# A feed-forward block and attention as one program: attention's weights and first rows prepared inside the feed-forward block

## The chip, the cores and the metric

The kernel runs on one core of a Trainium2 chip. The metric is device time in microseconds (us). The kernel before takes 1075.17 us, the median of three runs (1073.84 to 1076.18).

A core has five engines with one instruction stream each: TensorE (PE) multiplies matrices, VectorE (DVE) and ScalarE (ACT) work element by element, GpSimd (POOL) does the same and issues indirect DMAs, SyncE (SP) issues DMAs. They wait for each other on semaphores only. SBUF is the on-chip memory of 128 partitions; PSUM, eight banks of 128x512 floats, takes TensorE's results.

## The reference

The input is x of 8 x 256 rows of 256 numbers, float32: 2048 rows. A "macaron" block computes

```
x = x + 0.5 * FFN(layernorm(x))
x = x + attention(layernorm(x))
x = x + 0.5 * FFN(layernorm(x))
```

Both FFNs have the same weights. An FFN is the sum of two parts:

- *routed experts*: a router (256x8) picks the two best of 8 experts for each row, with softmax weights over the two. Each expert has room for 640 rows. It computes `(silu(gate) * up) @ w_down` with `gate_up = rows @ w_up_gate` (256x352) and w_down 176x256. Its rows are gathered back, weighted and added.
- *shared MLP*: the same form for every row, with 256x1408 and 704x256.

Attention has 16 heads of 128:

```
q = (x @ Wq + bq)   k = (x @ Wk + bk)   v = (x @ Wv + bv)        # 256 x 2048 each
logits = q @ k.T / sqrt(128) + mask                              # causal, 256 x 256 per batch and head
out = softmax(logits) @ v ;  return out @ Wo + bo                # 2048 x 256
```

## The kernel before, in words

**Products.** The hardware multiplies a rounded form of float32 here. Each operand is split into a rounded high part and the rounded rest, its low part, and each product is three: high by high, low by high, high by low (`matmul3`, L41 to L43). So each weight and each intermediate that TensorE reads costs one rounding (mostly on ScalarE) and one subtraction (mostly on VectorE, `sub_rounded`, L59; for weights often GpSimd).

**Rows.** The running x stays in SBUF as 16 tiles of 128 rows. Four tiles are a chunk (512 rows, two batches of attention). Layer norm (class `LayerNorm`, L138) is done chunk by chunk: VectorE computes moments, GpSimd the inverse root by a power (L175 is VectorE's subtraction and scaling), TensorE transposes, ScalarE and VectorE split the transposed rows.

**Three calls.** `macaron` calls `ffn_block` ("f1_"), clears the semaphores, and calls `attention_block` ("at_") and `ffn_block` ("f2_"). Each call opens a `Block` of its own, so a barrier of all engines stands between two of them, and each allocates its own tensors.

**FFN.** Each engine's function is written by hand in the order in which the engine works: row preparation, router and scatter to a buffer in DRAM; then a loop over 8 experts, interleaved with the first half of the shared MLP; then the second half in twelve *late slots* (`late_slot`, slots 0 to 11, six for each of the chunks 2 and 3). In a slot TensorE computes an up product of the shared MLP and the down product of two slots before, ScalarE a silu and a rounding, VectorE the product (L377) and the low part. GpSimd meanwhile issues 32 gathers (L527), two for each of the 16 tiles, of the experts' results; there are 8 buffers for them, so from the 17th gather on GpSimd waits until VectorE has added an older pair of tiles. VectorE does these additions (`combine`, L820) in slots 5 to 11, two tiles each, and the last pair after the slots; the additions of chunk c stand behind that chunk's sum of the shared MLP (L389).

**Attention before its loop.** SyncE loads the query weights in four quarters into two buffers, and the first group's keys, values and output weights. ScalarE and VectorE split quarters 0 and 1, ScalarE and GpSimd quarters 2 and 3. Rows 0 to 1023 are normalised by VectorE, then transposed and split; keys of the first head and eight tiles of queries follow; among the latter VectorE normalises chunks 2 and 3.

**Attention's loop.** Four groups of four heads, four pairs of batches: 64 (head, pair) *steps*, in rounds of eight. A step's work for one pair (512 rows) is on TensorE: scores of this step (12 products of 128 and 256 columns, for each batch the upper 128 queries against 128 keys and the lower 128 against 256), transposes of the softmax weights of the step before, keys for the next, output products of two steps before, weights by values of one before. VectorE takes the masked row maxima from PSUM (L1380: it adds the causal mask, scales, writes the result and reduces in one custom instruction), ScalarE exponentiates (L1282), VectorE takes reciprocals (L1387), ScalarE and GpSimd scale (L1204). In some steps value products or query products are added. The values need the rows of a pair at constant addresses, so SyncE copies them from `XT` to `XV` (`load_pair`, two DMAs) once per pair. GpSimd splits the next group's weights in a group's last four steps. Raw values have a buffer RV, raw output weights a buffer RO.

A `wait_ge(sem, n)` at an engine holds everything behind it on that engine until the semaphore is n or more.

## Time and profile before

| | before |
|---|---|
| median of three runs | 1075.17 us |
| profiled execution | 1076.35 us |
| its span, first to last instruction | 1074.6 us |
| mean granted clock of TensorE | 0.969 of full |
| TensorE busy | 983.5 us, 92% |
| VectorE, ScalarE, GpSimd busy | 685.3, 590.8, 380.7 us |
| first FFN, attention, second FFN | 0 to 228, 228 to 852, 852 to 1075 us |

A timeline row gives the start of an instruction, how long it takes, the line and operation with its output and inputs, and in brackets the time the engine was idle before it, with the engine and tile that released it. A row may stand for several instructions (xN). In a row of a stretch, PE's entry is its busy time, and PEclk the mean clock granted to TensorE, where 1.00 is 2.4 GHz.

### The profile page before, as it was taken

How to read it: one execution, taken by the hardware profiler on the slowest of the kernel's cores; microseconds unless marked ns; L12 is line 12 of the kernel's file. 1: busy time of each engine (PE TensorE's matmuls, PEld its weight loads, DVE VectorE, ACT ScalarE, POOL GpSimd, SP SyncE). 2: the span in 40 equal slices, each digit the busy share in tenths (PEclk: the TensorE clock that was granted, in tenths of full speed). 3: DMA queues.
4: the chain of work that ended last, by engine and by line, in shares of the span. 5: the costliest groups of instructions: out<-in, count | busy, mean ns of one | idle time of the engine just before them, and what ended most of it. 6: DMA issues, size and time to landing. Idle time of an engine off the chain costs nothing. (4 is left out here: it accounts for less than half of the span.)

```text
span 1074.6 us, 21831 instructions
## 1 busy us (share of the span) xinstructions
PE 983.5 (92%) x6737; PEld 900.6 (84%) x6737; DVE 685.3 (64%) x1865; ACT 590.8 (55%) x1465; POOL 380.7 (35%) x407
## 2 busy tenths in 40 slices
PE   5998999946999999999999999999999689799996
PEld 4877998836899999999999999899999578799885
DVE  7854553778666666676676666666766596455456
ACT  4344674233765765666666657656666343466531
POOL 4672234735621241211233112412111247432275
PEclk9998999978999999999999999999999899899998
DMA  9424662353110121011111101100110222356434
GB/s 305 134 100 132 192 170 84 93 153 96 42 41 1 41 74 57 8 39 39 59 39 39 39 0 39 59 31 8 39 40 1 56 66 98 107 175 185 123 88 148
DMA packets 84467, 87.07 MB, mean 81 GB/s; under 512 B 15632, under 2 KB 70080, under 8 KB 84416
## 3 DMA queue, kind: packets, MB, share of 16 engines
q1 hardware_dynamic: 67776, 59.17, 17.9%
q0 software_dynamic: 6144, 16.79, 4.9%
q10 hardware_dynamic: 10496, 10.49, 2.8%
q8 instruction: 26, 0.43, 0.2%
q14 instruction: 25, 0.20, 0.1%
HBM read 43.43 MB, written 26.21 MB: 65 GB/s over the span
## 5 line engine op out<-in xcount | busy, mean ns | idle before, releaser
L1204 POOL TENSOR_SCALAR at_weights<-at_weights,at_rsum 128x128 f32<-128x128 f32 (+1 forms) x128 | 96.7, 766 | 429.6 <-DVE at_rsum L1387 429.6
L1282 ACT ACTIVATE at_weights<-at_weights,at_neg_max 128x128 f32<-128x128 f32 (+1 forms) x256 | 113.7, 451 | 1.5 <-DVE at_neg_max L1380 1.5
L1391 DVE SCALAR_TENSOR_TENSOR at_headT_lo<-ps,at_bias,at_headT_hi 128x512 fp32r<-128x512 f32 x64 | 48.1, 751 | 87.1 <-ACT at_headT_hi L1305 87.1
L362 ACT ACTIVATE f_silu<-ps 128x512 f32<-128x512 f32 (+1 forms) x48 | 28.8, 599 | 116.3 <-PE ps L43 116.3
L41 PE MATMUL ps<-at_xT_hi,at_wq_hi 128*128 (+1 forms) x256 | 75.3, 294 | 12.9 <-DVE at_k_lo L1391 7.2
L527 POOL DMA_INDIRECT f_gathered<-expert_out,f_gather_ix_all x64 | 72.4, 1131 | 36.3 <-issue 18.3
L1277 ACT ACTIVATE at_weightsT_hi<-ps 128x384 fp32r<-128x384 f32 x128 | 55.9, 490 | 45.3 <-PE ps L1559 45.2
L1380 DVE CUSTOM_DVE_ANT_0 at_weights<-ps,causal 128x128 f32<-128x128 f32 (+1 forms) x256 | 76.1, 354 | 2.6 <-PE ps L43 2.3
L1299 ACT ACTIVATE at_q_hi<-at_q_full 128x512 fp32r<-128x512 f32 x64 | 43.1, 674 | 58.2 <-DVE at_q_full L1400 58.2
L1391 DVE SCALAR_TENSOR_TENSOR at_k_lo<-ps,at_bias,at_k_hi 128x512 fp32r<-128x512 f32 x64 | 48.1, 751 | 42.1 <-ACT at_k_hi L1294 42.1
L41 PE MATMUL ps<-at_k_hi,at_q_hi 128*128 128x128 f32 (+1 forms) x256 | 73.8, 288 | 0.9 <-DVE at_q_lo L59 0.9
L41 PE MATMUL ps<-at_wo_hi,at_headT_hi 128*128 128x256 f32 x256 | 72.6, 284 | 2.2 <-DVE at_headT_lo L1391 2.2
L42 PE MATMUL ps<-at_xT_lo,at_wq_hi 128*128 (+1 forms) x256 | 74.1, 290 | 0.0
L43 PE MATMUL ps<-at_xT_hi,at_wq_lo 128*128 (+1 forms) x256 | 74.1, 289 | 0.0
L41 PE MATMUL ps<-f_xT_hi,f_sh_up_hi 128*128 128x512 f32 x176 | 71.8, 408 | 2.2 <-DVE f_prod L377 1.3
L784 DVE TENSOR_TENSOR f_prod<-f_silu,ps 128x320 f32<-128x320 f32 x64 | 31.3, 489 | 65.5 <-PE ps L43 40.4
L501 POOL DMA_INDIRECT expert_in<-f_xn,f_scatter_ix x64 | 65.2, 1019 | 21.5 <-issue 18.0
L377 DVE TENSOR_TENSOR f_prod<-f_silu,ps 128x512 f32<-128x512 f32 (+1 forms) x48 | 33.0, 688 | 61.5 <-PE ps L43 37.5
L59 DVE TENSOR_TENSOR at_v_lo<-ps,at_v_hi 128x512 fp32r<-128x512 f32 x64 | 44.3, 692 | 43.2 <-ACT at_v_hi L1310 43.2
L43 PE MATMUL ps<-at_weightsT_hi,at_v_lo 128*128 128x256 f32 (+1 forms) x256 | 71.5, 279 | 0.0
L43 PE MATMUL ps<-at_wo_hi,at_headT_lo 128*128 128x256 f32 x256 | 71.5, 279 | 0.0
L42 PE MATMUL ps<-at_wo_lo,at_headT_hi 128*128 128x256 f32 x256 | 71.5, 279 | 0.0
(194 smaller groups left out, 3564.9 us busy)
## 6 DMA issues: line engine op xcount, KB each, us to landing
f_ex_rows<-expert_in SPq DMA_DIRECT2D x16, 640.0 KB, 4.4
expert_out<-f_ex_out ACTq DMA_DIRECT2D x16, 640.0 KB, 4.6
at_xT_pair_hi<-at_xT_hi SPq DMA_DIRECT2D x16, 512.0 KB, 3.1
at_xT_pair_lo<-at_xT_lo SPq DMA_DIRECT2D x16, 512.0 KB, 3.8
expert_in<-zeros SPq DMA_DIRECT2D x2, 2560.0 KB, 15.5
f_raw_wu<-in_L_ffn_w_up_gate SPq DMA_DIRECT2D x32, 128.0 KB, 3.2
f_raw_up<-n_L_ffn_shared_w_up_gate SPq DMA_DIRECT2D x8, 320.0 KB, 4.0
x<-in_L_attn_x SPq DMA_DIRECT2D x4, 512.0 KB, 5.6
```

The lines of the kernel that those rows point to most:

```text
L41: nc.tensor.matmul(out, s_hi, m_hi, start=first, stop=False, **kw)
L42: nc.tensor.matmul(out, s_hi, m_lo, start=False, stop=False, **kw)
L43: return nc.tensor.matmul(out, s_lo, m_hi, start=False, stop=last, **kw)
L59: return eng.tensor_tensor(out_lo, full, hi.bitcast(F32), ALU.subtract)
L501: nc.gpsimd.indirect_dma_start(out=xbuf, out_offset=bass.IndirectOffsetOnAxis(ap=SCI[c][:, z:z + 1], axis=0), in_=ln.xn[c][:, a, :], in_of ...
L527: nc.gpsimd.indirect_dma_start(out=G[:, t % GB, k, :], out_offset=None, in_=ybuf, in_offset=bass.IndirectOffsetOnAxis(ap=GIX[:, t // CT, k ...
L1204: nc.gpsimd.tensor_scalar(PR[:, u, 0, cols], PR[:, u, 0, cols], RS[:, u, 0, t:t + 1], None, ALU.mult).then_inc(s_norm[0], 1)
L1277: nc.scalar.activation(PT.hi[:, b, :], bank(TB[b], 3 * P), ACT.Copy).then_inc(s_pt_hi, 1)
L1282: nc.scalar.activation(PR[:, u, b, cols], PR[:, u, b, cols], ACT.Exp, bias=NM[:, u, b, t:t + 1], scale=-1.0, accum_out=SUM[:, b, t:t + 1]) ...
L1299: nc.scalar.activation(q_cols(Q.hi, r), q_full(r), ACT.Copy).then_inc(s_pr_hi, 1)
L1380: nc.vector.tensor_tensor_reduce(out=PR[:, u, b, cols], in0=bank(SB[b], 3 * P)[:, cols], in1=C.causal[:, (1 - t) * P:2 * P], scale=-SCALE, ...
L1391: nc.vector.scalar_tensor_tensor(out=lo, in0=bank(b), scalar=bias, in1=hi.bitcast(F32), op0=ALU.add, op1=ALU.subtract).then_inc(s_pr_lo, 1)
```

## The change

1. **One program.** `ffn_block` and `attention_block` become `ffn_parts` and `attention_parts`, which return the functions of each engine in parts. The first FFN and attention stand in one `Block`; no barrier and no clear stands between them. The semaphores are cleared after attention, ahead of the second FFN.
2. **An address plan.** Tensors are placed by hand in three regions, named after the part of the FFN up to which they are in use: early, experts, late. Attention's query and key weights lie where the FFN's early tensors were, values and small tensors where the experts' were, queries and the like where the late ones are. `xT` is shared by all.
3. **Attention's preparation inside the FFN.** SyncE loads all query weights, the first keys and the biases behind the rows of the first expert. GpSimd splits one query quarter after each of the experts 0 to 3 and two keys after each of 4 and 5. Additions stand in slots 2, 4, 5, 6, 8, 9, 11 (`PAIR_AT`, both FFNs). Moments of chunks 0, 1, 2 follow in VectorE's slots 4, 6, 10; GpSimd computes root and shift between its gathers; ScalarE normalises (`normalise_act`), no longer VectorE; TensorE transposes chunks 0 and 1 in slots 7 and 9. The bias of the first four query tiles is added by ScalarE (QA = 4).
4. **Scores.** High and low keys lie side by side in one tensor. For the upper 128 queries one product of the high queries with both (256 columns) takes the place of two; VectorE adds the mask to the low half first (LOWM) and takes the maxima over the sum of both halves.
5. **One raw buffer.** Raw values and raw output weights share RVO; each load waits for the splits of the other.

The core of the difference, without changes of indentation:

```diff
 # macaron
-        ffn_block(first_sems, nc, "f1_", ps, C, X, w, x, None, xbuf, ybuf, True)
+        f1 = ffn_parts(first_sems, nc, "f1_", arena, ps, C, X, XT, w, x, None, xbuf, ybuf, True)
+        at = attention_parts(first_sems, nc, "at_", arena, ps, C, X, XT, io, f1)
+        with nc.Block() as block:
+            @block.sync
+            def _(sp):
+                f1.sync_early(sp)
+                at.sync_early(sp)
+                f1.sync_experts(sp)
+                at.sync_late(sp)
...
+                f1.pool_experts(pool, at.pool_between_experts)
+                f1.pool_late(pool, at.pool_between_gathers)
+                at.pool_main(pool)
...
         first_sems.clear()
-        attention_block(Sems(nc), nc, "at_", ps, C, X, io)
-        ffn_block(Sems(nc), nc, "f2_", ps, C, X, w, None, o, xbuf, ybuf, False)
+        f2 = ffn_parts(Sems(nc), nc, "f2_", arena, ps, C, X, XT, w, None, o, xbuf, ybuf, False)
 # LayerNorm
+    def normalise_act(self, nc, act, X, c):
+        u = c % 2
+        if c >= len(self.xn):
+            act.wait_ge(self.s_tp, 2 * (c - len(self.xn) + 1))
+        act.wait_ge(self.s_rstd, 2 * c + 2)
+        for a in range(CT):
+            ins = nc.scalar.activation(self.xn[c % len(self.xn)][:, a, :], X[:, c * CT + a, :], ACT.Identity,
+                                       bias=self.shift[u][:, a:a + 1], scale=self.rstd[u][:, a:a + 1])
+        ins.then_inc(self.s_xn, 1)
+
+    def root_and_shift(self, pool, consts, c):
+        u = c % 2
+        pool.wait_ge(self.s_step, 3 * c + 3)
+        pool.tensor_tensor(self.rstd[u][:], self.var_eps[u][:], consts.minus_half[:], ALU.pow).then_inc(self.s_rstd, 1)
+        pool.wait_ge(self.s_rstd, 2 * c + 1)
+        pool.tensor_tensor(self.shift[u][:], self.minus_mean[u][:], self.rstd[u][:], ALU.mult).then_inc(self.s_rstd, 1)
 # FFN
+    PAIR_AT = (2, 4, 5, 6, 8, 9, 11)
...
-                if 5 <= k < 12:
-                    combine((2 * (k - 5), 2 * (k - 5) + 1))
+            if k in PAIR_AT:
+                i = PAIR_AT.index(k)
+                combine((2 * i, 2 * i + 1))
+            if k in between:
+                between[k](dve)
 # attention, SyncE
+    def sync_early(sp):
+        for r in range(QR):
+            sp.dma_start(RQ[:, r, :, :], io["L0_attn_Wq"][:, q_quarter(r)]
+                         .rearrange("(k p) n -> p k n", p=P)).then_inc(s_wq_in, 16)
+        for j in range(HG):
+            load_k(sp, 0, j)
...
+    def sync_late(sp):
+        sp.wait_ge(before.s_edn, before.downs_done)
+        sp.wait_ge(before.s_ybuf, before.rows_stored)
+        load_v(sp, 0)
+        sp.wait_ge(before.s_hlo, before.hidden_done)
+        sp.wait_ge(before.s_comb, 2 * X.shape[1])
...
-                sp.wait_ge(s_wv, 2 * (g + 1))
-                load_v(g + 1)
-                next_pairs(g, NPAIR)
                 sp.wait_ge(s_wo, 2 * HG * (g + 1))
-                load_o(g + 1)
+            load_v(sp, g + 1)
+            next_pairs(g, NPAIR)
+            sp.wait_ge(s_wv, 2 * (g + 2))
+            load_o(sp, g + 1)
 # attention, GpSimd
+    def split_q(pool, r):
+        if r == 0:
+            pool.wait_ge(s_wq_in, 16 * QR)
+            for c in range(NCH):
+                pool.wait_ge(before.s_scat[c], before.scattered)
+        split(pool, WQ.hi[:, :, q_quarter(r)], WQ.lo[:, :, q_quarter(r)], RQ[:, r, :, :], s_wq, 2 * r)
+
+    pool_between_experts = {r: (lambda pool, r=r: split_q(pool, r)) for r in range(QR)}
+    pool_between_experts[QR] = lambda pool: (split_first_k(pool, 0), split_first_k(pool, 1))
+    pool_between_experts[QR + 1] = lambda pool: (split_first_k(pool, 2), split_first_k(pool, 3))
+    pool_between_gathers = {7: lambda pool: ln.root_and_shift(nc.gpsimd, C, 0),
+                            10: lambda pool: ln.root_and_shift(nc.gpsimd, C, 1)}
 # attention, ScalarE
+    def act_rows(act):
+        act.wait_ge(before.s_ybuf, before.rows_stored)
+        ln.normalise_act(nc, act, X, 0)
+    def act_rows_and_split(act):
+        ln.split_hi(nc, act, XT, ps, 0, LNB[0])
+        ln.normalise_act(nc, act, X, 1)
+    act_between = {6: act_rows, 8: act_rows_and_split, 10: lambda act: ln.split_hi(nc, act, XT, ps, 1, LNB[1])}
 # attention, VectorE
+    dve_between = {3: dve_bias, 4: lambda dve: dve_moments(dve, 0), 6: lambda dve: dve_moments(dve, 1),
+                   8: lambda dve: ln.split_lo(nc, dve, XT, ps, 0, LNB[0]), 10: dve_second}
...
-                    for t, cols in enumerate((slice(0, P), slice(P, 3 * P))):
+                nc.vector.tensor_tensor(LOWM[:, b, :], bank(SB[b])[:, P:2 * P], C.causal[:, P:2 * P], ALU.add
+                                        ).then_inc(s_lm, 1)
+            for b in range(2):
+                hold(dve, s_lm, 2 * n + b + 1)
+                for t in range(2):
+                    mask = C.causal[:] if t else LOWM[:, b, :]
...
 # attention, TensorE
+    pe_between = {2: pe_bias, 7: pe_first_rows, 9: pe_second_rows}
...
+                both = KK[:, :, b * S:b * S + P]
+                q_hi, q_lo = q(0)
+                nc.tensor.matmul(bank(SB[b])[:, 0:2 * P], q_hi, both, start=True, stop=False, skip_group_check=True)
+                nc.tensor.matmul(bank(SB[b])[:, 0:P], q_lo, both[:, 0, :], start=False, stop=False, skip_group_check=True)
+                k = KK[:, 0, b * S:(b + 1) * S], KK[:, 1, b * S:(b + 1) * S]
+                ins = matmul3(nc, bank(SB[b])[:, 2 * P:4 * P], q(1), k, False, True, skip_group_check=True)
```

How instructions stand on the engines, in four places.

**GpSimd, gathers of the first FFN** (`f_gathered` is the buffer of gathered rows; `f1_combined` counts VectorE's additions). Before, from the first gather:

```order
L527 DMA f_gathered<-expert_out,f_gather_ix_all 128x256 [waits f1_ybuf]
L527 DMA f_gathered<-expert_out,f_gather_ix_all 128x256 x15
L527 DMA f_gathered<-expert_out,f_gather_ix_all 128x256 [waits f1_combined]
L527 DMA f_gathered<-expert_out,f_gather_ix_all 128x256
```

After, from the first gather to the second root:

```order
L603 DMA f_gathered<-expert_out,f_gather_ix_all 128x256 [waits f1_ybuf]
L603 DMA f_gathered<-expert_out,f_gather_ix_all 128x256 x15
L237 TENSOR_TENSOR at_rstd_143<-at_var_eps_141,minus_half 128x4 [waits at_ln_step]
L239 TENSOR_TENSOR at_shift_147<-at_minus_mean_145,at_rstd_143 128x4 [waits at_ln_rstd]
L603 DMA f_gathered<-expert_out,f_gather_ix_all 128x256 [waits f1_combined]
L603 DMA f_gathered<-expert_out,f_gather_ix_all 128x256
L603 DMA f_gathered<-expert_out,f_gather_ix_all 128x256 [waits f1_combined]
L603 DMA f_gathered<-expert_out,f_gather_ix_all 128x256
L603 DMA f_gathered<-expert_out,f_gather_ix_all 128x256 [waits f1_combined]
L603 DMA f_gathered<-expert_out,f_gather_ix_all 128x256
L237 TENSOR_TENSOR at_rstd_144<-at_var_eps_142,minus_half 128x4 [waits at_ln_step]
L239 TENSOR_TENSOR at_shift_148<-at_minus_mean_146,at_rstd_144 128x4 [waits at_ln_rstd]
```

The sixteen gathers to the first wait stand as before; now a root and a shift (`at_rstd`, `at_shift`) stand behind them, and again behind six more gathers.

**ScalarE, late slots of the first FFN.** Before, the last slots and the step into attention:

```order
L368 ACTIVATE f_hidden_hi<-f_prod 128x512 [waits f1_prod,f1_down_psum]
L362 ACTIVATE f_silu<-ps 64x512 [waits f1_prod,f1_up_psum]
L368 ACTIVATE f_hidden_hi<-f_prod 128x512 [waits f1_prod,f1_down_psum]
L368 ACTIVATE f_hidden_hi<-f_prod 64x512 [waits f1_prod,f1_down_psum]
L235 UNCONDITIONAL_BRANCH
L1259 UNCONDITIONAL_BRANCH [waits barrier_Pool_Activation_PE_DVE_SP_release]
L1267 ACT_TABLE_LOAD
```

After, slots 6 to 8 (`at_xn` are attention's normalised rows; `at_ln_rstd` counts GpSimd's roots and shifts):

```order
L434 ACTIVATE f_silu<-ps 128x512 [waits f1_prod,f1_up_psum]
L440 ACTIVATE f_hidden_hi<-f_prod 64x512 [waits f1_prod,f1_down_psum]
L230 ACTIVATE at_xn_135<-x,at_shift_147,at_rstd_143 128x256 [waits at_ln_rstd,f1_ybuf]
L230 ACTIVATE at_xn_135<-x,at_shift_147,at_rstd_143 128x256 x3
L434 ACTIVATE f_silu<-ps 128x512 [waits f1_prod,f1_up_psum]
L440 ACTIVATE f_hidden_hi<-f_prod 128x512 [waits f1_prod,f1_down_psum]
L434 ACTIVATE f_silu<-ps 128x512 [waits f1_prod,f1_up_psum]
L440 ACTIVATE f_hidden_hi<-f_prod 128x512 [waits f1_prod,f1_down_psum]
L260 ACTIVATE xT_hi<-ps 128x512 [waits at_xT_psum] x2
L230 ACTIVATE at_xn_136<-x,at_shift_148,at_rstd_144 128x256 [waits at_ln_rstd]
L230 ACTIVATE at_xn_136<-x,at_shift_148,at_rstd_144 128x256 x3
```

Four activations, and a wait for GpSimd ahead of them, stand among the silus and roundings; a second set follows behind the rounding of the first transposed rows.

**TensorE, one batch's scores of a step.** Before, and the first product of the next batch:

```order
L41 MATMUL ps<-at_k_hi,at_q_hi 128x128
L42 MATMUL ps<-at_k_lo,at_q_hi 128x128
L43 MATMUL ps<-at_k_hi,at_q_lo 128x128
L41 MATMUL ps<-at_k_hi,at_q_hi 128x256
L42 MATMUL ps<-at_k_lo,at_q_hi 128x256
L43 MATMUL ps<-at_k_hi,at_q_lo 128x256
L41 MATMUL ps<-at_k_hi,at_q_hi 128x128
```

After, and again the first of the next batch:

```order
L1630 MATMUL ps<-at_k,at_q_hi 128x256
L1631 MATMUL ps<-at_k,at_q_lo 128x128
L80 MATMUL ps<-at_k,at_q_hi 128x256
L81 MATMUL ps<-at_k,at_q_hi 128x256
L82 MATMUL ps<-at_k,at_q_lo 128x256
L1630 MATMUL ps<-at_k,at_q_hi 128x256
```

Two products over 128 columns (high by high keys, and by low keys) are one over 256.

**VectorE, the maxima of a step.** Before, from the first:

```order
L1380 ISA at_weights,at_neg_max<-ps,causal 128x128
L1380 ISA at_neg_max 128x1
L1380 ISA at_weights,at_neg_max<-ps,causal 128x256
L1380 ISA at_neg_max 128x1
L1380 ISA at_weights,at_neg_max<-ps,causal 128x128
```

After, with the two additions to the low halves ahead:

```order
L1505 TENSOR_TENSOR at_low_masked<-ps,causal 128x128 x2
L1511 ISA at_weights,at_neg_max<-ps,at_low_masked 128x128
L1511 ISA at_neg_max 128x1
L1511 ISA at_weights,at_neg_max<-ps,causal 128x256
L1511 ISA at_neg_max 128x1
L1511 ISA at_weights,at_neg_max<-ps,at_low_masked 128x128
```

The maxima have the same shapes; those of the upper queries take the sum of both halves in place of the mask.

## Rows read from the trace of the kernel before

**Rows 1.** Stretches: us, busy us of each engine (instructions), PEclk, DMA share, GB/s.
```profile
175.00:221.20 46.20, 44.33 (x258) 38.82 (x256) 28.16 (x54) 12.95 (x23) 35.26 (x32) 1.00 0.31 87
221.20:268.20 47.00, 23.38 (x135) 21.62 (x135) 38.82 (x82) 14.56 (x21) 19.29 (x17) 0.75 0.42 130
268.20:845.00 576.80, 569.31 (x4100) 527.30 (x4101) 382.09 (x1089) 376.50 (x1017) 146.62 (x194) 1.00 0.10 34
```

**Rows 2.** Timeline of GpSimd: start us, us, instruction [idle before <-releaser].
```profile
197.96 1.01 POOL L527 DMA_INDIRECT f_gathered<-expert_out,f_gather_ix_all  x1 [0.30 <-issue]
...
221.05 1.01 POOL L527 DMA_INDIRECT f_gathered<-expert_out,f_gather_ix_all  x1 [0.30 <-issue]
...
232.59 1.24 POOL L182 TENSOR_TENSOR at_rstd<-at_var_eps,minus_half 128x4 f32<-128x4 f32 x1 [0.87 <-DVE at_var_eps L166]
```

**Rows 3.** Timeline of the FFN's late slots, VectorE and ScalarE.
```profile
189.19 0.69 DVE L377 TENSOR_TENSOR f_prod<-f_silu,ps 128x512 f32<-128x512 f32 x1 [2.87 <-PE ps L43]
...
198.89 0.60 ACT L362 ACTIVATE f_silu<-ps 128x512 f32<-128x512 f32 x1 [3.05 <-PE ps L43]
...
223.94 0.48 DVE L820 SCALAR_TENSOR_TENSOR x<-f_gathered,f_combine_w,x 128x256 f32<-128x256 f32 x1 [2.44 <-DMA f_gathered<-expert_out,f_gather_ix_all]
```

**Rows 4.** Timeline of the handover, VectorE, GpSimd and TensorE.
```profile
228.57 0.75 DVE L159 BATCH_NORM_STATS2 at_stats<-x 128x6 f32<-128x256 f32 x2 [2.09 <-PEq L132]
...
257.69 2.50 DVE L175 TENSOR_SCALAR at_xn<-x,at_mean_var,at_rstd 128x256 f32<-128x256 f32 x1
...
257.70 2.34 POOL L59 TENSOR_TENSOR at_wv_lo<-at_raw_v,at_wv_hi 128x1024 fp32r<-128x1024 f32 x1
...
260.94 0.55 PE L41 MATMUL ps<-at_xT_hi,at_wq_hi 128*128 128x256 f32 x1 [4.29 <-DVE at_q_full L1400]
...
268.21 0.33 PE L41 MATMUL ps<-at_k_hi,at_q_hi 128*128 128x128 f32 x1 [0.94 <-DVE at_q_lo L59]
```

**Rows 5.** A stretch of the first queries.
```profile
245.00:250.00 5.00, 4.87 (x23) 4.87 (x24) 2.58 (x4) 2.76 (x4) 2.62 (x2) 0.50 0.31 117
```

**Rows 6.** Timeline beside the experts, GpSimd and VectorE.
```profile
108.63 1.78 POOL L59 TENSOR_TENSOR f_ex_up_lo<-f_raw_wu,f_ex_up_hi 128x736 fp32r<-128x736 f32 x1 [2.38 <-ACT f_ex_up_hi L537]
...
114.90 0.48 DVE L59 TENSOR_TENSOR f_hidden_lo<-f_prod,f_hidden_hi 128x320 fp32r<-128x320 f32 x1
```

**Rows 7.** Timeline of TensorE, scores of one step and what follows them.
```profile
442.62 0.27 PE L41 MATMUL ps<-at_k_hi,at_q_hi 128*128 128x128 f32 x1
...
444.06 0.82 PE L1559 MATMUL ps<-ident,at_weights 128*128 128x128 f32 x6
```

**Rows 8.** Groups by form, VectorE, 84 to 172: busy us, mean ns | idle before.
```profile
L784 DVE TENSOR_TENSOR f_prod<-f_silu,ps 128x320 f32<-128x320 f32 x16 | 7.8, 489 | 22.6 <-PE ps L43 20.4 <-ACT f_silu L596 2.2
```

**Rows 9.** Timeline of one attention step, VectorE and ScalarE.
```profile
438.30 0.28 DVE L1380 CUSTOM_DVE_ANT_0 at_weights<-ps,causal 128x128 f32<-128x128 f32 x1
...
444.47 0.28 DVE L1380 CUSTOM_DVE_ANT_0 at_weights<-ps,causal 128x128 f32<-128x128 f32 x1
...
440.29 0.69 ACT L1294 ACTIVATE at_k_hi<-ps,at_bias 128x512 fp32r<-128x512 f32 x1
440.87 0.39 ACT L1282 ACTIVATE at_weights<-at_weights,at_neg_max 128x128 f32<-128x128 f32 x1
...
442.97 0.69 ACT L1305 ACTIVATE at_headT_hi<-ps,at_bias 128x512 fp32r<-128x512 f32 x1
```

**Rows 10.** Timeline of GpSimd and TensorE, and DMA issues: KB each, us to landing.
```profile
442.61 0.73 POOL L59 TENSOR_TENSOR at_wo_lo<-at_raw_o,at_wo_hi 128x256 fp32r<-128x256 f32 x1
...
448.86 0.39 PE L41 MATMUL ps<-at_wv_hi,at_xT_pair_hi 128*128 128x512 f32 x1
...
at_xT_pair_lo<-at_xT_lo SPq DMA_DIRECT2D x16, 512.0 KB, 3.8
```

**Rows 11.** Timeline of VectorE, end of attention and start of the second FFN.
```profile
850.81 1.22 DVE L1430 TENSOR_TENSOR x<-x,ps 128x1024 f32<-128x1024 f32 x1 [2.98 <-PE ps L43]
852.72 1.41 DVE L159 BATCH_NORM_STATS2 f_stats<-x 128x6 f32<-128x256 f32 x4 [0.69 <-PEq L1016]
```

More of the change, by code:

```diff
@@ L7 @@
+from collections import namedtuple
 from contextlib import ExitStack
@@ new lines, in ffn_parts @@
+    MS = sb("chosen_sum", [P, E])
+    PK = sb("pos", [P, TOP_K * CT])
+    POS = sb("onehot_pos", [P, TOP_K * CT, E])
+    OVER = sb("over", [P, TOP_K * CT])
+    SLOT = sb("slot", [P, TOP_K * CT])
+    SCI = [sb(f"scatter_ix{c}", [P, TOP_K * CT], U32) for c in range(NCH)]
+    s_const = sem("const")
+    s_x = [sem(f"x{c}") for c in range(NCH)]
+    s_wr = sem("w_router")
+    s_wu_raw, s_wd_raw = sem("sh_up_raw"), sem("sh_down_raw")
+    s_fill = sem("fill")
+    s_rt = sem("router_split")
+    s_su_hi, s_su_lo = sem("sh_up_hi"), sem("sh_up_lo")
@@ new lines, in ffn_parts @@
+    s_ybuf = sem("ybuf")
+    s_exp, s_cw = sem("gap_exp"), sem("combine_w")
+    s_gat = [sem(f"gather{s}") for s in range(GB)]
+    s_comb = sem("combined")
+    s_out = sem("out")
+    bank = lambda b, n=CHUNK, p=P: ps[0:p, b * CHUNK:b * CHUNK + n]
+    EH = [m[:, 0:CAP] for m in (H.hi, H.lo)]
+    LO = P // 2
+    assert IR <= LO and JR == LO
+    hcols = lambda q: slice(q % HS * CHUNK, (q % HS + 1) * CHUNK)
+    assert NJ % HS == 0 and NJ % 2 == 0 and 2 * CAP <= HS * CHUNK
+    jrows = lambda q: P if q < JF else JR
@@ new lines, in pool_experts, with weights_up, expert @@
+    def pool_experts(pool, between):
+        def weights_up(e):
+            pool.wait_ge(s_ewu_hi, e + 1)
+            sub_rounded(nc.gpsimd, WU.lo[:], raw_wu[:], WU.hi[:]).then_inc(s_ewu_lo, 1)
+        def expert(e):
+            pool.wait_ge(s_ewd_hi, e + 1)
+            sub_rounded(nc.gpsimd, WD.lo[:], raw_wd[:], WD.hi[:]).then_inc(s_ewd_lo, 1)
+        weights_up(0)
+        for e in range(E):
+            expert(e)
+            if e < E - 1:
+                weights_up(e + 1)
+            if e in between:
+                between[e](pool)
@@ new lines, in attention_parts @@
+    O.lo = late.tensor(tag + "headT_lo", [P, 2, CHUNK], F32R)
+    XV = Split(late, tag + "xT_pair", [P, KD, CHUNK])
+    PR = late.tensor(tag + "weights", [P, 2, 2, 3 * P])
+    PT = Split(late, tag + "weightsT", [P, 2, 3 * P])
+    O.hi = late.tensor(tag + "headT_hi", [P, 2, CHUNK], F32R)
+    s_bo_in = sem("bo_in")
+    s_bias, s_bt, s_bcol = sem("bias_in"), sem("biasT_psum"), sem("bias_cols")
+    s_rk = [sem(f"raw_k_in{j}") for j in range(HG)]
+    s_wq_in = sem("wq_in")
+    s_wq = sem("wq")
```

2367 lines of the change are left out of this document (1197 added, 1170 removed).

## The prediction

> **What bounds the kernel now.** I read the stretches first [rows 1], because the change touches three stages that have different limits. From the first scores of attention to its end (268.2 to 845) TensorE is busy for 569.3 of 576.8 us at full clock: work taken off TensorE there is time, work added elsewhere is free until it makes TensorE wait. In the late part of the first FFN (175 to 221.2) it is busy for 44.3 of 46.2. Between the two lie 47.0 us in which it works for 23.4, at a mean clock of 0.75: the handover. So the second look went to the handover, event by event, and the third to one ordinary step of attention, to see what slack the other engines have behind TensorE.
>
> The handover, in order: GpSimd issues its 32nd gather of the FFN at 221.05 [rows 2]; its rows land and the last sums start at 223.94 [rows 3]; after that come the last FFN sum, the semaphore clear and a barrier, and attention's first instruction starts at 228.57 [rows 4]. Then layer norm, transposes, keys and the first queries run as one chain that bounces between engines. Its worst piece is the normalisation of rows 1024 to 1535: one VectorE instruction takes 2.50 us while GpSimd subtracts for 2.34, and TensorE waits 4.29 [rows 4]. The first scores start at 268.21.
>
> **Part 1: the handover.** I walk the new order with the old durations. The FFN's late slots take some 4.2 us each, slot 5 half (slot 4's product starts at 189.19, slot 7's silu at 198.89 [rows 3]). VectorE now adds rows 0 to 511 in slots 2 and 4, so their moments are done in slot 4, at about 194.3. GpSimd's root and shift for them stand behind the 16th gather, issued at 197.96 and done at 199.0 [rows 2]. The root takes 1.24 [rows 2]; with the small product and two waits I take 1.8, so they are there at 200.8. ScalarE waits for them in slot 6, ahead of the silu of slot 7, which ran at 198.89. Four activations of 128x256 at 0.5 end at 202.8, and TensorE's transposes wait for them. VectorE, held by gather 16 (landed near 200.9) and by the second moments, comes to slot 7 at 204.3, so the FFN sum that TensorE's next down product needs is done at 206.9, against 203.9 where TensorE wants it. The second root stands behind gather 22 and repeats this at ScalarE in slot 8. GpSimd pays 3.6 us for the two pairs; the 32nd gather goes to about 224.3, its rows land at 227.2 (2.9 after issue, as 223.94 less 221.05), and TensorE leaves the FFN at 226.1 instead of 221.2.
>
> What lies behind is short. Weights of queries and keys are ready, rows 0 to 1023 are transposed, so keys start at 226.1 at once. ScalarE is late: it normalises rows 1024 to 1535 first, whose root stands behind the last gather (227.0), and comes to the keys at 229.0. Four query tiles cost it two biased halves (0.4 each), a handshake and the rounding, 1.75 each, from 229.8 to 237; then rows 1536 to 2047 with their root, to 240; then four tiles at about 1.7. Scores start near 247 instead of 268.2: **21 us less**. From both sides: 25 if ScalarE's waits hide in each other; 10 if TensorE runs at 1.2 GHz for all the queries and the slots lose another 2 (after waits of about 4 us its granted clock was 0.50 between 245 and 250, with 23 products in 4.87 us [rows 5], 0.21 each against 0.12 [rows 7]; 96 products are 9 us more).
>
> The added splits and loads are covered. The splits of the query weights move to GpSimd beside the experts. There its own subtraction is free at 110.41, the new copy and subtraction (1.04 and 2.41) end at 114.0, and VectorE's next subtraction from SBUF starts at 114.90 [rows 6]. If that cover were gone it would cost up to 2 us for each of four experts. Twelve DMAs are issued by SyncE behind the first expert's rows, some 6 us, in a stretch in which it waits for TensorE.
>
> The 2.50 us instruction [rows 4] shows what a collision is like: 0.4 of work behind GpSimd's 2.34. The Trainium skill (SBUF — State Buffer, Who interferes with whom) says that a VectorE instruction in a two-port mode or with both inputs in SBUF and a GpSimd instruction that reads SBUF exclude each other for the whole of one. The trace agrees. By that rule four splits would cost up to four times 2.4 us where they met such an instruction. By their times [rows 6] they don't, and the sum has nothing for them.
>
> **Part 2: scores.** Each of 64 score sets has 12 products and now has 10: for each of two batches one product over high and low keys side by side (256 columns) replaces two over 128. The columns stay the same, 1152 per batch. The old 12 start at 442.62 and the next work at 444.06 [rows 7]: 1.44 us, 0.12 a product, while 2 times 1152 columns at 2.4 GHz would be 0.96. So the instruction is what costs, not the column, and two fewer save 0.24: 64 times 0.24 is 15.4 us.
>
> The Trainium skill (TensorE: Matmul & The Clock Gate, Back-to-back issue gap) has two prices. By its isolated gap, N/2.4 + 2.5 ns, two products of 128 and one of 256 differ by 2.5 ns and the saving is 0.3 us in all; by its sustained 81 ns for 128 columns it is 10.4. The rows speak for an instruction price, above both.
>
> VectorE pays for it with two masked additions of 128x128 a step. The trace has none from PSUM of that size; its 128x320 takes 0.489 and its custom maximum over 128x128 0.28 [rows 8, 9]. I take 0.21 each as they follow one another and 0.05 for the waits on them: 0.47. Free would be the lower end; two of 0.49 with waits, 1.1, the upper.
>
> Does it stay hidden? The ring that must close once a step is: first maximum (0.36 with its readout), exponentials of batch 0 (two of about 0.49), keys high 0.58 (440.29 to 440.87), exponentials of batch 1, the wait for their reciprocal and the scaling 2.10 (to 442.97), head high 0.69 and head low with its handshake 0.8: 5.5. The period is 6.17 (438.30 to 444.47) [rows 9]. With 0.47 the ring needs 6.0, TensorE 5.93. So in ordinary steps a little of the 0.24 is lost, in steps with value or query products none. I take **12 us less** of 15.4; the ends are 16 less and, with 1.1, a ring of 6.6, 28 more.
>
> **Part 3: waits added.** Raw value and output weights share one buffer now. SyncE loads the values only when the last output split of a group is done, at 443.34 [rows 10], and the pair of transposed rows stands behind that in its queue. TensorE reads the pair at 448.86. SyncE needs 0.2 to wake, 0.5 for the value load, 1.3 for the pair; the low half lands 3.8 after issue [rows 10], at 448.5 alone and some 1.6 later with 512 KB ahead of it, while TensorE comes 1.0 earlier by then. A wait of 0 to 2.3, three groups: I take 2 us, ends 0 and 7. Output weights have over 20 us. The semaphore clear moves to the end of attention: there the gap is 0.69 (852.03 to 852.72) [rows 11], after the FFN 2.1 [rows 4], so **1.4 more**. In both FFNs the row additions come earlier, but in the second the last gather, not the last addition, sets the end, so it stays.
>
> **Sum.** 1076.35 for the profiled execution, less 21, less 12, plus 2, plus 1.4: 1046.75. It stands 1.2 above the median of 1075.17, so 1045.6 there; I say 1046.
>
> **Rivals.**
> - *Both gains whole.* 25 and 16 less, no wait for pairs: 1075.2 - 41 + 1.4 = 1036. For it speaks that ScalarE has 200 us free in attention; against, the slots of part 1, where ScalarE waits for GpSimd twice.
> - *The handover moves the wait rather than removes it.* 10 less: 1057. GpSimd was already the last to finish the FFN, and now carries two more pairs in that queue.
> - *Scores save nothing*, because columns count or the ring takes it: 1058. For it speaks that the ring is 0.1 longer than TensorE's step; against, the 0.12 of every product whatever its width. The isolated gap of the skill gives this time as well.
> - *The ring becomes the bound (slower).* If the two additions and their waits cost 1.1, the ring is 6.6 against 6.17 and all 64 steps pay 0.43: 28 more, and 1075.2 - 21 + 3.4 + 28 = 1086. It decides from about 0.95 a step, where the handover's gain is spent. Against it speaks 0.28 for the maximum over as many elements, which does more.
>
> **Chances.** Forecast 0.52 (1040 to 1052), both gains whole 0.14, handover 0.15, scores 0.13, slower ring 0.06. The range reaches into the first three rivals: 1033 to 1061. A measurement of this kernel tells 0.2%, some 2 us, from no change: faster 0.93, within it 0.02, slower 0.05.
>
> **What would show it.** In the profile of the changed kernel: the first scores at 244 to 251, TensorE's last product of the first FFN near 226, ScalarE waiting for GpSimd's shift twice between 199 and 211. Attention from the first scores to the end of TensorE's work: 577 less 12. Scores at 1.20 a set. VectorE's additions at 0.28 each. TensorE waits on the pair's DMA three times, under 2.3 each. A gap of 2.1 ahead of the second FFN. I am wrong if scores start after 255, if TensorE idles over 15 us in attention's steps on VectorE's or ScalarE's tiles, or if the experts (84 to 172) take longer than now.

## The result and the profile after

The kernel after takes 1063.3 us, the median of four runs (1061.32 to 1064.56), against 1075.38 before (median of four runs beside it); the ratio is 0.9883, with a 95% interval of 0.9866 to 0.9899. It is 12 us faster, where 29 were forecast, and lies above the range that was given (1033 to 1061). The profiled execution has a span of 1062.8 us, 11.8 less than before.

Stretches of the kernel after, cut at the end of the first FFN's products, at the first scores and at the start of VectorE's last addition of attention:

```profile
175.00:226.66 51.66, 48.42 (x277) 42.48 (x276) 37.24 (x89) 20.28 (x38) 39.87 (x39) 0.97 0.32 94
226.66:248.71 22.05, 16.56 (x120) 15.86 (x118) 15.62 (x28) 13.85 (x27) 5.25 (x4) 0.92 0.30 96
248.71:836.00 587.29, 569.98 (x3994) 524.11 (x3994) 407.58 (x1218) 378.21 (x1018) 146.30 (x194) 0.99 0.10 35
```

The last stretch of [rows 1] ends 5.8 us ahead of that addition. Up to the same event the kernel before has:

```profile
268.21:850.81 582.60, 573.46 (x4122) 531.02 (x4122) 382.83 (x1090) 377.18 (x1018) 146.62 (x194) 1.00 0.10 34
```

The first scores start at 248.71 instead of 268.21, and TensorE works for 16.6 of the 22.1 us between, where it worked for 23.4 of 47.0. The long stretch shows the other half of the story. From the first scores to the start of VectorE's last addition there were 582.6 us before (268.21 to 850.81 in [rows 4, 11]) and there are 587.3 now, although 128 products are gone. TensorE's busy time fell by 3.5 us, and its idle time rose from 9.1 to 17.3. The account of the spans:

| part | forecast | measured |
|---|---|---|
| start of the first scores | -21 | -19.5 |
| first scores to start of the last addition | -12 and +2 | +4.7 |
| gap ahead of the second FFN | +1.4 | +1.2 |
| second FFN | 0 | +1.8 |
| sum | -29.6 | -11.8 |

So nearly all that is missing is in attention's loop. The length of a step, from its first score product to that of the next, tells where (these are differences of TensorE's start times; "e" are the experiments below):

| step | what it holds | before | after | e1 | e2 | e3 | e6 | e11 | e12 |
|---|---|---|---|---|---|---|---|---|---|
| 18 | nothing extra | 6.17 | 6.01 | 6.01 | 6.16 | 6.25 | 6.02 | 6.04 | 6.25 |
| 20 | values, new pair, raw buffer just freed | 9.32 | 13.07 | 9.37 | 10.79 | 10.59 | 9.20 | 9.43 | 9.29 |
| 24 | values, new pair, start of a round | 9.47 | 9.69 | 10.09 | 9.46 | 10.10 | 9.26 | 9.47 | 9.37 |
| 28 | values, new pair | 9.34 | 9.38 | 9.40 | 9.32 | 9.38 | 9.20 | 9.44 | 9.29 |

Steps 4, 20 and 36 are 3.67, 3.75 and 3.50 longer than before: 10.9 us. Ordinary steps are 0.15 shorter, steps 16, 24, 32, 40 and 48 are 0.2 to 0.5 longer. Step 20 of the kernel after, GpSimd, SyncE's queue and TensorE:

```profile
425.87 0.74 POOL L98 TENSOR_TENSOR at_wo_lo<-at_raw_v_o,at_wo_hi 128x256 fp32r<-128x256 f32 x1
...
426.63 0.37 SPq L1230 DMA_DIRECT2D at_raw_v_o<-in_L_attn_Wv  x1
427.21 0.61 SPq L1240 DMA_DIRECT2D at_xT_pair_hi<-xT_hi  x1
427.86 0.61 SPq L1240 DMA_DIRECT2D at_xT_pair_lo<-xT_lo  x1
...
433.93 0.49 PE L80 MATMUL ps<-at_wv_hi,at_xT_pair_hi 128*128 128x512 f32 x1 [2.17 <-DMA at_xT_pair_lo<-xT_lo]
```

GpSimd ends the last output split at 426.6. Only then does SyncE issue the value load, and the pair's two loads behind it. Their data land while TensorE stands still for 2.17 us. That much was foreseen. What follows was not. The next four microseconds as stretches (columns as in [rows 1]; the last three numbers are the granted clock, the DMA share and GB/s):

```profile
434.00:436.00 2.00, 2.00 (x7) 1.59 (x8) 0.00 (x0) 0.00 (x0) 0.00 (x0) 0.68 0.00 0
436.00:438.00 2.00, 2.00 (x6) 1.63 (x5) 0.69 (x1) 0.60 (x1) 0.00 (x0) 0.50 0.00 0
```

The granted clock is 0.68 and then 0.50, which is 1.2 GHz, and TensorE, busy throughout, has 7 and 6 of the value products in two microseconds, where it has 11 in e3 at full clock (shown there). In the whole loop of this trace the clock is below full in three places only, each behind one of the three waits for the pair.

### The profile page after: what moved, and what is told of

It reads as the page before. It is cut to its first block and busy times, and to the rows that moved or that the text cites. A ratio compares the mean times of both kernels' runs of the same rounds, so it can differ in the third digit from the quotient of the medians.

```text
span 1062.8 us, 21782 instructions
## 1 busy us (share of the span) xinstructions
PE 978.3 (92%) x6609; PEld 892.3 (84%) x6609; DVE 696.2 (66%) x1975; ACT 598.0 (56%) x1485; POOL 389.6 (37%) x417
## 5 line engine op out<-in xcount | busy, mean ns | idle before, releaser
L80 PE MATMUL ps<-xT_hi,at_wq_hi 128*128 (+1 forms) x256 | 73.6, 288 | 6.9 <-DVE at_k L1522 6.9
L80 PE MATMUL ps<-xT_hi,f_sh_up_hi 128*128 128x512 f32 x176 | 72.1, 410 | 2.2 <-DVE f_prod L449 1.2
L1439 ACT ACTIVATE at_v_hi<-ps 128x512 fp32r<-128x512 f32 x64 | 38.3, 599 | 63.1 <-PE ps L82 63.0
L81 PE MATMUL ps<-xT_lo,at_wq_hi 128*128 (+1 forms) x256 | 72.8, 285 | 0.0
L82 PE MATMUL ps<-xT_hi,at_wq_lo 128*128 (+1 forms) x256 | 72.8, 284 | 0.0
L80 PE MATMUL ps<-at_weightsT_hi,at_v_hi 128*128 128x256 f32 (+1 forms) x256 | 70.2, 274 | 1.7 <-DVE at_weightsT_lo L98 0.9
L80 PE MATMUL ps<-f_ex_xT_hi,f_ex_up_hi 128*128 128x320 f32 (+1 forms) x192 | 62.8, 327 | 9.0 <-ACT f_ex_out L698 5.4
L81 PE MATMUL ps<-at_weightsT_lo,at_v_hi 128*128 128x256 f32 (+1 forms) x256 | 70.7, 276 | 0.0
L81 PE MATMUL ps<-xT_lo,f_sh_up_hi 128*128 128x512 f32 x176 | 70.1, 398 | 0.0
```

The lines of the kernel that those rows point to most:

```text
L80: nc.tensor.matmul(out, s_hi, m_hi, start=first, stop=False, **kw)
L81: nc.tensor.matmul(out, s_hi, m_lo, start=False, stop=False, **kw)
L82: return nc.tensor.matmul(out, s_lo, m_hi, start=False, stop=last, **kw)
L1439: nc.scalar.activation(V.hi[:, a, :], bank(bank_of(value_tile(0, w) + a)), ACT.Copy).then_inc(s_pr_hi, 1)
```

## The experiments

Twelve products a set are "old scores" below. All times are medians. The experiments ran in three groups, e1 to e4, e5 to e8 and e9 to e12, with medians of the kernel before beside them of 1075.6, 1076.7 and 1075.0. A difference between kernels of two groups is uncertain by as much, so there the step lengths of the traces are given too.

**e1, pair 1 ahead of the values.**

```diff
         with sp.Fori(0, NG - 1) as g:
...
+            next_pairs(g, 1)
             sp.wait_ge(s_wo, 2 * HG * (g + 1))
             load_v(sp, g + 1)
-            next_pairs(g, NPAIR)
+            next_pairs(g, NPAIR, 1)
```

> The kernel after, with one edit in SyncE's loop: the rows of pair 1 are loaded ahead of the wait for the output splits and of the load of the next values, not behind them. Theory A (the pair rows arrive late three times, and each wait also costs clock): steps 4, 20 and 36 of attention go from 12.8 to 13.1 us to 9.1 to 9.4 as before, the waits on the pair's DMA of 2.1 us go, the granted clock is 1.00 behind them, and the time falls by 3 times 3.6, 10.9 us, to 1052.4. Rival B (attention is longer because VectorE's added work holds TensorE back): only the two recorded waits of 2 us go, and the time stays above 1059. Rival C (the value load and the pair's two loads collide wherever they stand): the wait moves to another step and the time is the same within 2 us.

Measured 1052.6 us (1049.82 to 1054.48), ratio 0.9777 (0.9748 to 0.9806): 10.7 less than the kernel after. The stretch of step 20 in e1:

```profile
425.00:427.00 2.00, 2.00 (x18) 1.83 (x17) 1.38 (x5) 1.26 (x5) 1.27 (x2) 1.00 0.23 86
427.00:429.00 2.00, 1.95 (x12) 1.36 (x10) 0.75 (x1) 1.42 (x4) 0.24 (x1) 1.00 0.00 0
```

TensorE does not wait for the pair, its clock is 1.00, the step takes 9.37. SyncE's queue in e1:

```profile
405.12 0.60 SPq L1240 DMA_DIRECT2D at_xT_pair_hi<-xT_hi  x1
405.77 0.62 SPq L1240 DMA_DIRECT2D at_xT_pair_lo<-xT_lo  x1
422.41 0.38 SPq L1230 DMA_DIRECT2D at_raw_v_o<-in_L_attn_Wv  x1
```

Theory A holds, B and C fall. The value load is still issued 1.33 us after the start of step 20, as in the kernel after; the pair, no longer behind it, is issued 17 us ahead of it, long before TensorE needs it.

**e2, the late pair alone, put into the kernel before.**

```diff
                 sp.wait_ge(s_wv, 2 * (g + 1))
+                sp.wait_ge(s_wo, 2 * HG * (g + 1))
                 load_v(g + 1)
                 next_pairs(g, NPAIR)
-                sp.wait_ge(s_wo, 2 * HG * (g + 1))
                 load_o(g + 1)
```

> The kernel before, with the order of the kernel after in SyncE's loop alone: value weights and all pair loads of a group stand behind the wait for the group's last output split (the raw buffers stay two, nothing else is changed). Theory A: steps 4, 20 and 36 of attention take some 3 to 3.6 us more each, and the time goes from 1075.4 to 1085 to 1086. Rival B (the order alone costs nothing, the shorter steps of the kernel after or its placement made the pair late): 1075 to 1078.

Measured 1081.4 us (1079.0 to 1085.59), ratio 1.0057 (1.0041 to 1.0073). Slower, but by 6, not 10: the three steps are 1.45, 1.47 and 1.41 longer, not 3.6. The rest of the 6 is not in these steps (in its trace step 0 is 1.17 longer and the second FFN 1.9). So neither theory holds as stated: the order alone costs, but less than half of what it costs in the kernel after. TensorE's wait in e2, then the stretches at and behind it:

```profile
451.16 0.49 PE L41 MATMUL ps<-at_wv_hi,at_xT_pair_hi 128*128 128x512 f32 x1 [1.55 <-DMA at_xT_pair_lo<-at_xT_lo]
```

```profile
451.00:453.00 2.00, 1.84 (x8) 1.55 (x9) 0.00 (x0) 0.16 (x1) 0.00 (x0) 1.00 0.00 0
453.00:455.00 2.00, 2.00 (x16) 1.81 (x14) 0.86 (x2) 1.04 (x2) 0.00 (x0) 1.00 0.00 0
```

The same place in e3 (told next), wait and stretch:

```profile
433.55 0.49 PE L80 MATMUL ps<-at_wv_hi,at_xT_pair_hi 128*128 128x512 f32 x1 [1.27 <-DMA at_xT_pair_lo<-xT_lo]
```

```profile
434.00:436.00 2.00, 2.00 (x11) 1.62 (x10) 0.13 (x1) 0.60 (x1) 0.00 (x0) 1.00 0.00 0
```

After waits of 1.55 and 1.27 us the clock stays at 1.00, and the step pays the wait and nothing more. After 2.17 it fell. It is so in all three steps of each kernel: waits of 1.25 to 1.55 in e2 and e3 left the clock at 1.00, waits of 1.93 to 2.17 in the kernel after and in e4 brought it to 0.50. e2 and e3 both have the old scores, and no run has a short wait with the new ones, so that the length of the wait decides is the plain reading and was not tested by itself. Why the wait is longer with the new scores the traces show, counted from the start of step 17: the value load is issued after 22.08 us both in e3 and in the kernel after, and the pair lands after 29.03 and 29.26, but TensorE is ready for it after 27.88 in e3 and after 27.21 in the kernel after.

**e3, the kernel after with old scores.**

```diff
-                nc.tensor.matmul(bank(SB[b])[:, 0:2 * P], q_hi, both, start=True, stop=False, skip_group_check=True)
-                nc.tensor.matmul(bank(SB[b])[:, 0:P], q_lo, both[:, 0, :], start=False, stop=False, skip_group_check=True)
+                k0 = KK[:, 0, b * S:b * S + P], KK[:, 1, b * S:b * S + P]
+                matmul3(nc, bank(SB[b])[:, 0:P], q(0), k0, True, False, skip_group_check=True)
...
-                nc.vector.tensor_tensor(LOWM[:, b, :], bank(SB[b])[:, P:2 * P], C.causal[:, P:2 * P], ALU.add
-                                        ).then_inc(s_lm, 1)
...
-                    mask = C.causal[:] if t else LOWM[:, b, :]
+                    mask = C.causal[:] if t else C.causal[:, P:2 * P]
```

> The kernel after, with the scores of the kernel before: 12 products a set, no addition to the low half on VectorE, maxima straight from the scores; the address plan and the rest stay. Theory A (a set saves 0.21 us of TensorE, and VectorE's additions give some of it back only in steps that begin with value products): the set goes from 1.23 to 1.44, the ordinary step from 6.02 to 6.23, steps 16, 24, 32, 40 and 48 gain no more than 0.1, and the time rises by 10 to 12 us to 1074. Rival B (columns count, or the ring has taken it all): 1063, within 2 us. In both, the output products (12 a step, 0.119 us apart after and 0.114 before) tell whether that loss comes with the scores or with the rest: if they are back at 0.114, the scores or VectorE's work cause it; if they stay at 0.119, where tensors lie does.

Measured 1068.0 us (1067.61 to 1069.28): 4.7 more than the kernel after, not 11. Ordinary steps rise by 0.23 as theory A has it, but steps 4, 20 and 36 fall by 2.3, 2.5 and 2.1, as just told. So in the kernel after the new scores were worth 5 us only: what they gave in 64 steps, the pair took back in three. Steps 16, 24 and so on stay long without VectorE's additions (10.10 in step 24), so that part of theory A is wrong. The 12 output products of an ordinary step take 1.44 us here and 1.42 in the kernel after, against 1.36 before, so that loss does not come with the scores.

**e12, old scores where no pair is late** (the edit of e3 on the kernel e6, below).

> The kernel of both edits with ScalarE's loop written out, and the scores of the kernel before (12 products, no additions on VectorE). The pair is not late here, so the scores stand alone. Theory A (each set saves its full 0.23 us, and the kernel after lost that in the longer wait for the pair): 64 times 0.23 is 14.7 more, 1061. Rival B (a step saves less than its scores do, as VectorE's additions hold TensorE in steps with value or query products): under 11 more, below 1057.

Measured 1056.75 us (1055.89 to 1057.72), 10.6 more than e6, of the group before. Each taken against the kernel before beside it, the difference is 12.3, and the steps 0 to 62 of the two traces differ by 11.4 in sum. Ordinary steps differ by 0.23, value steps by 0.09 (9.29 against 9.20 in step 28). So B's mechanism holds; its bound of 11 is met by the medians alone.

**e11, wider additions** (on e6; the added half is not used).

```diff
-                nc.vector.tensor_tensor(LOWM[:, b, :], bank(SB[b])[:, P:2 * P], C.causal[:, P:2 * P], ALU.add
+                nc.vector.tensor_tensor(LOWM[:, b, :], bank(SB[b])[:, 0:2 * P], C.causal[:], ALU.add
...
-                    mask = C.causal[:] if t else LOWM[:, b, :]
+                    mask = C.causal[:] if t else LOWM[:, b, P:2 * P]
```

> The kernel of both edits with ScalarE's loop written out, and VectorE's two additions a step made over 256 columns instead of 128 (the second half alone is used). They go from 0.24 to about 0.37 us each, 0.27 a step. Theory A (the ring of VectorE and ScalarE needs 6.0 us, as the prediction counted it, and TensorE 6.02): ordinary steps go to 6.25 or 6.3 and the time rises by 10 to 16 us to 1058. Rival B (the ring has slack, since steps of 6.02 have no wait of TensorE at all): under 3 us more, 1046 to 1049.

Measured 1050.25 us (1049.95 to 1050.72), 4.1 more than e6 (5.8 against the kernel before beside each; 4.5 by the steps). Groups by form on VectorE, the additions of the kernel after and of e11 (busy us, mean ns):

```profile
L1505 DVE TENSOR_TENSOR at_low_masked<-ps,causal 128x128 f32<-128x128 f32 x128 | 30.9, 283 | 0.0
```

```profile
L1506 DVE TENSOR_TENSOR at_low_masked<-ps,causal 128x256 f32<-128x256 f32 x122 | 45.6, 415 | 0.0
```

0.13 us more each, 0.27 a step, and ordinary steps do not move (6.04 against 6.02): behind TensorE the ring has at least a quarter of a microsecond of slack there. Value steps go from 9.20 to 9.43: there it has none. Neither theory holds as stated: the slack is where A denied it, and missing in the steps that B did not part from the others.

**e4, the first value split later.**

```diff
         ln.root_and_shift(nc.gpsimd, C, 2)
-        split_v(0)
         ln.root_and_shift(nc.gpsimd, C, 3)
+        split_v(0)
```

> The kernel after, with GpSimd's split of the first value weights behind the fourth root instead of ahead of it. Theory A (in the handover VectorE's last FFN additions, one of which took over 3 us, are held by GpSimd's subtraction of the value weights, 2.45 us; TensorE waits 3.04 for the keys behind them and then has half the clock for 3 us): the additions take 0.48 each, TensorE's wait at the third query tile falls to about 0.5, its clock stays full, the first scores start at 244.5 instead of 248.7, and the time falls by 4 us to 1059. Rival B (ScalarE or VectorE's moments of rows 1536 to 2047 set the first scores anyway): they start after 247.5 and the time is within 1.5 us of 1063.

Handover of the kernel after, timeline of GpSimd, VectorE and TensorE, and a stretch:

```profile
227.59 2.45 POOL L98 TENSOR_TENSOR at_wv_lo<-at_raw_v_o,at_wv_hi 128x1024 fp32r<-128x1024 f32 x1
...
226.82 3.90 DVE L900 SCALAR_TENSOR_TENSOR x<-f_gathered,f_combine_w,x 128x256 f32<-128x256 f32 x3 [1.46 <-DMA f_gathered<-expert_out,f_gather_ix_all]
...
232.69 0.39 PE L80 MATMUL ps<-xT_hi,at_wq_hi 128*128 128x256 f32 x1 [3.04 <-DVE at_k L1522]
...
248.71 0.39 PE L1630 MATMUL ps<-at_k,at_q_hi 128*128 128x256 f32 x1 [2.44 <-DVE at_q_lo L98]
```

```profile
234.00:237.00 3.00, 3.00 (x17) 3.00 (x16) 0.21 (x1) 1.51 (x3) 0.00 (x0) 0.54 1.03 313
```

The same two views of e4:

```profile
226.93 1.28 DVE L900 SCALAR_TENSOR_TENSOR x<-f_gathered,f_combine_w,x 128x256 f32<-128x256 f32 x3 [1.57 <-DMA f_gathered<-expert_out,f_gather_ix_all]
...
230.18 0.39 PE L80 MATMUL ps<-xT_hi,at_wq_hi 128*128 128x256 f32 x1 [1.27 <-DVE at_k L1522]
...
245.95 0.39 PE L1630 MATMUL ps<-at_k,at_q_hi 128*128 128x256 f32 x1 [3.34 <-DVE at_q_lo L98]
```

```profile
234.00:237.00 3.00, 3.00 (x27) 3.00 (x27) 2.83 (x13) 2.40 (x5) 0.69 (x1) 1.00 0.00 0
```

Three additions to x take 3.90 us while GpSimd subtracts for 2.45, and 1.28 without it. TensorE's wait falls from 3.04 to 1.27, its clock in 234 to 237 from 0.54 back to 1.00. Scores start 2.8 earlier, not 4.2, as ScalarE, which normalises the last rows from 238.38 to 240.46, is then late with the queries' rounding (TensorE waits 3.34 ahead of the scores). Time 1059.6 us (1057.56 to 1062.52), 3.7 less: A, though the runs of the two kernels overlap (1061.32 to 1064.56 for the kernel after), and the earlier start in the traces is the firmer figure.

**e5, both edits.**

> The kernel after with both edits: pair 1 loaded ahead of the values, and GpSimd's first value split behind the fourth root. They act in different stages (a late pair in three steps of attention, a collision in the handover), so the gains should add: 10.7 and 3.7 less than the 1063.3 of the kernel after, 1049. If they share a cause, the sum is smaller and the time stays at 1051 or more.

Measured 1050.2 us (1049.19 to 1050.9). That is 13.1 less than the kernel after, between the 14.4 of a full sum and the bound given for a shared cause. Against the kernel before beside each, e1 and e4 gain 14.9 together and e5 gains 14.4: the gains add up within the noise.

**e6 and e10, loops written out** (on e5).

```diff
-        with act.Fori(1, NR - 1) as d:
+        for d in range(1, NR - 1):
             round(d, False, False)
```

> The kernel of both edits, with ScalarE's loop over the six middle rounds of attention written out (the other engines keep theirs). Theory A (after each jump back to the start of its loop ScalarE stands still for 0.4 to 0.8 us ahead of the keys' bias, put down to issue in the trace, and TensorE waits behind it): steps 16, 24, 32, 40 and 48 go from 9.7 to 10.1 us to 9.4, the issue waits on ScalarE go, and the time falls by 2 us. Rival B (VectorE's work is what is late there): the steps stay at 9.7 and over. Rival C (six times the code has to be fetched, and that costs more than the jump): issue waits turn up in other steps and the time rises.

> The kernel of both edits with the loop over the middle rounds written out on ScalarE, VectorE and TensorE (SyncE and GpSimd keep theirs). Theory A (each jump back costs TensorE's weight load and VectorE a little too: 0.2 to 0.5 us of issue, six times): 1 to 3 us less than the 1046.1 with ScalarE's alone. Rival B (TensorE's code, over 500 products a round, has to be fetched six times as often and TensorE stands still for it): more than 1048, with issue waits spread over the steps.

ScalarE's waits for issue in attention, in e5 (us in total, times, longest):

```profile
ACT at_k L1409 <- issue: 2.6, 5, 0.7
ACT at_weightsT_hi L1392 <- issue: 2.1, 1, 2.1
```

The five are in the steps 16, 24, 32, 40 and 48; the one of 2.1 is in step 48. In e6 there are none, steps 16, 24, 32, 40 and 48 take 9.24 to 9.30 instead of 9.8 to 10.1, and the time is 1046.1 us (1045.54 to 1046.64), 4.1 less than e5: theory A, at twice its 2 us. Its waits are not all of it. Value steps without one, such as step 28, go from 9.38 to 9.20 as well.

With VectorE's and TensorE's loops written out too (e10) the time is **1039.9 us** (1039.04 to 1040.67), ratio to before 0.9665 (0.9643 to 0.9686). That is 6.2 less than e6, of which 2.3 is an earlier start of the first scores, ahead of everything that the edit touches; the steps are 4.2 shorter in sum. It is more than the 3 that theory A allowed, and no fetch wait turned up. Value steps fall from 9.20 to 8.97, which no issue wait in e6's trace accounts for. Steps 56 and 60, which stand outside the loops in every kernel, take 8.99 and 8.97 in the kernel after already. So it is standing inside the loops that lengthens the others; how was not taken apart.

**e7, e8 and e9, where tensors lie** (on e5, e5 and e6), for the slower output products. The orders of allocation in the late region, and the padding:

```diff
 # e7
-    WO, headT_lo, XV, PR, PT
+    PR, headT_lo, XV, WO, PT
 # e8
+        ctx.enter_context(nc.sbuf_tensor("pad", [P, 8], F32))
         XT = Split.__new__(Split)
 # e9
-    WO, headT_lo, XV, PR, PT, headT_hi
+    WO, PR, XV, PT, headT_lo, headT_hi
```

> The kernel of both edits, with the output weights some 18 KB further up in each partition of SBUF (softmax weights and output weights change places in the plan, headT low and the pair move 2 to 6 KB). Theory A (where the output weights lie sets the spacing of the output products): 12 products of a step go from 1.42 us to near the 1.36 of the kernel before, 0.06 us a step, 3 to 4 us in all. Rival B (something else makes them slower): they stay at 1.42.

> The kernel of both edits with 32 bytes of padding ahead of the transposed rows: every tile of attention and of the FFN's plan starts at a multiple of 64 bytes instead of 32 bytes beside one. Theory A (a product over 256 columns costs 0.118 instead of 0.107 because its rows begin in the middle of a 64-byte piece): output and query products go to 0.112 or less, TensorE's busy time falls by some 5% of attention's 570 us, and the time falls by over 20 us. Rival B (alignment to 32 bytes is all that counts): no spacing changes and the time is that of both edits within 2 us.

> The kernel of both edits with ScalarE's loop written out, and the low heads moved 20 KB up in each partition to lie beside the high heads, as in the kernel before (softmax weights, the pair and transposed weights move down by up to 12 KB). Theory A (the place of the stationary operand of the output products sets their spacing): the 12 output products of a step go from 1.42 us to 1.36, and the time from 1046 to 1043. Rival B (the spacing comes from something else than the place of either operand): 1.42 and 1046.

Measured 1050.8 (one execution), 1051.0 (1048.27 to 1051.23) and 1046.05 us (one execution); the output products of an ordinary step stay at 1.41 or 1.42 in all three. Rival B each time. What makes them 5% slower than before stays open; it is worth 0.05 to 0.08 us a step, by estimate 3 to 5 us in 64.

## Why the prediction was wrong, point by point

- *The handover* (21 less, 19.5 measured). Its walk held up to the end of the FFN: TensorE's last product there ends at 226.8 (226.1 forecast), and ScalarE waited for GpSimd's shift twice between 199 and 211. In the kernel after, ScalarE:

```profile
200.35 2.08 ACT L230 ACTIVATE at_xn<-x,at_shift,at_rstd 128x256 f32<-128x256 f32 x4 [3.94 <-POOL at_shift L239]
...
210.22 2.08 ACT L230 ACTIVATE at_xn<-x,at_shift,at_rstd 128x256 f32<-128x256 f32 x4 [3.05 <-POOL at_shift L239]
```

  What it missed is GpSimd's value split, which it had among the rows ([rows 4] has this very collision) and did not walk past VectorE's last sums: 2.8 us of the start of the scores and 3.7 of the median by e4. That the number came within 1.5 is in part luck: without the collision (e4) the scores start at 245.95, 22.3 earlier than before, so the walk behind the FFN was a little too long elsewhere. The splits beside the experts cost nothing, as said: TensorE's work on the experts spans 84.2 to 172.0, before it spanned 83.9 to 171.9.
- *The pair's waits: the step that failed.* Part 3 took 2 us for three groups, with ends 0 and 7. The waits themselves came out at the top of its "0 to 2.3" (2.13, 2.17 and 2.05), 6.3 us in sum. Its own walk gives 2.3 whenever the value load stands ahead of the pair, which it does in every group; the 0.7 a group that it took has no reason beside it. And each wait was followed by products at half the clock, which the sum put at nothing. Together 3.6 us a group, 10.9 by the steps and 10.7 by e1. The prediction had used [rows 5] to price a fall of the clock in the handover's bad case, and left it out here. With 10.9 in place of 2 the sum is 1055. What is left of the miss is in the smaller terms below, in the handover's 1.5 and in the second FFN's 1.8.
- *Scores.* 15.4 were gross, less ring losses 12. A set went from 1.44 to 1.23 (0.21, not 0.24), 13.4 in all; the net of 12 came out at 10.6 to 12.3 (e12), so the size of this term was right. The price per instruction was near (0.105 us for a product of 128 columns merged into one of 256, where 0.12 was taken). The 10.4 that part 2 sets beside it counts the second 128 columns of the merged product as nothing. The ring was sized wrongly: it was put at 6.0 in ordinary steps, with none to lose in value steps. The opposite holds (e11): ordinary steps have slack, value steps lose 0.14 (e12).
- *Not forecast at all*: ScalarE's wait after each jump back (0.4 to 0.6 us in the kernel after, 2 to 3 us in sum), and slower output products (3 to 5 us).
- *The clear* (1.4 more): the gap ahead of the second FFN is 1.89 instead of 0.69.

```profile
839.14 1.41 DVE L200 BATCH_NORM_STATS2 f_stats<-x 128x6 f32<-128x256 f32 x4 [1.89 <-PEq L171]
```

- *The second FFN*: 1.8 longer here. From that row to the end it takes 223.7 us here and 222.4, 224.2 and 223.4 in e1, e3 and e4; before it took 221.9, and in e2, whose second FFN is that of before, 223.8. It is no effect of the change that these runs can tell.
- Of the rivals, *the ring becomes the bound* had its mechanism, but only in value steps and far from its price; *the handover moves the wait* did not come about. *Scores save nothing* has the time nearest to 1063, but by e12 they save their 12: the 1063 came from the forecast's own small term.

## What to carry to other kernels

When two loads come to share a buffer, look at what else stands in that queue: here a transfer that had nothing to do with the buffer was queued behind its wait, and it was the one that TensorE came to stand for. Price a wait of TensorE with the clock behind it: the waits of 1.25 to 1.55 us cost what they lasted, those of 2.05 to 2.17 cost 3.6 with what followed. And a saving on the bounding engine makes it arrive earlier at whatever other engines and queues set: the same edit that shortened the scores turned a wait of 1.3 us into one of 2.2 and a fallen clock.
